# The merge of four scan directions, moved from a stage of its own into the column scans

## The chip, the cores and the metric

The kernel runs on one core of one Trainium2 chip. The metric is the device time of one execution in microseconds. A core has TensorE (PE, matrix products; PEld is its weight loading), VectorE (DVE), ScalarE (ACT), GpSimd (POOL) and SyncE (SP), whose queue issues all DMAs of this kernel. TensorE writes to PSUM, eight banks of 2 KB a partition, and PSUM is read by VectorE and ScalarE.

## The reference

Two blocks follow each other on 8 images of 96 channels and 48x48 pixels. The first block, which the change is about:

```
x_proj       = x @ W_in                      # 96 -> 384: 192 for x_ssm, 192 for x_gate
x_2d         = silu(conv3x3_depthwise(x_ssm))             # 192 channels
B, C, delta  = x_2d @ W_sB, x_2d @ W_sC, softplus(x_2d @ W_sd)
h_t = exp(delta_t * A) * h_(t-1) + delta_t * B_t * x_t    # 16 states a channel, 48 steps
y_t = sum over states (C_t * h_t) + D * x_t               # the last term is the skip term
y1, y2: along each row, forward and backward; y3, y4: along each column
y_merged     = concat(y1, y2, y3, y4) @ W_merge + b_merge # 768 -> 192
out          = (y_merged * silu(x_gate)) @ W_out          # 192 -> 96
```

The second block does the like with one scan direction over its own order of tokens, a layer norm and a fused 1x1 convolution. All arithmetic of the merge is float32.

## The kernel before

The program is a row of stages, each a block with its own buffers and semaphores, and no stage begins before all engines have ended the one ahead: `row` (`bidir_block`, the row scans, with the first projection running inside as its guest), `col` (`bidir_block` without a guest), `merge` (`merge_block`), then `p2`, `seq` and `norm` for the second block.

A scan stage works on 48 tiles: 6 tiles for each of 8 images, a tile being 8 whole rows or columns of 48 steps. The 192 channels are taken in two halves of 96, so there are 96 half-steps; the first half of a tile is called even below and the second odd. In a half-step TensorE spreads the decays and the drives into PSUM in 12 fills (`fill`, lines 864 and 870), through two pairs of banks in turn; ScalarE empties each fill into `decay` (an Exp, line 946) or `drive` (a Copy, line 949); VectorE makes two scans over the half's 4704 columns, the forward one into `ahead` (line 988) and the backward one in place in `drive` (line 994). `reduce` (line 884) multiplies the scanned states with C in three groups of 32 matmul records for each direction, ScalarE copies the result (line 929) and SP stores it to `y` in DRAM. `drive` and `decay` have two buffers, `ahead` has one.

Order on an engine is the program's order: each engine runs `step` for half-step after half-step (`pipeline`, line 77), and a wait holds all that is behind it. TensorE's step of half-step q issues fill n, and between fills the reductions of earlier ones: the backward scan of q-2 after fills 1, 3 and 5, the forward scan of q-1 after fills 7, 9 and 11. So TensorE does the first half of its step while VectorE makes the forward scan of q-1, and the second half while it makes the backward scan of q-1. The forward scan of q waits for all fills of q as emptied and for the forward reduction of q-1. GpSimd builds C's block diagonal, `c_diag`, in four operations a tile (line 835); they wait for the reductions of the tile two before, and the forward reduction of the tile waits for them.

SP's step of a tile stores the results of the tile three before (line 790), then loads C (line 797) and 34 pieces of operands (lines 806 to 813), each behind waits on the buffers' last use.

`merge_block` goes over 48 tiles of 384 tokens (8 rows of an image) in row order, so a tile needs the column results of its whole image. A tile: load `y` (1152 KB), the activations `xact` and the input rows; 18 transposes of `y_in` in three pairs (line 1490), each pair read by VectorE, which adds the skip term (line 1529); two gate products and their Silu (lines 1475, 1557); 12 products with `w_merge` (line 1502); bias and gate in two operations of VectorE (line 1539); two products with `w_out` (line 1511), a copy (line 1564) and the store to `x_mid`. Its buffers are double or triple and all eight PSUM banks are in use.

Of the kernel before, what the change touches and what calls it, by code (L numbers as in the profile page):

```python
# [22 lines left out]
F32 = mybir.dt.float32  # L23
BF16 = mybir.dt.bfloat16
ALU = mybir.AluOpType
# [51 lines left out]
def pipeline(eng, body, per_trip, trips, depth):  # L77

    total = per_trip * trips
    for trip in range(PEELED):  # L80
        for place in range(per_trip):
            body(Stage(trip, place, per_trip, total))
    with eng.Fori(PEELED, trips) as trip:
# [592 lines left out]
def bidir_block(nc, ctx, tag, kind, a_log, consts, scratch, first_dir, operands, project=None):  # L676
# [50 lines left out]
    if project:  # L727
        guest = Projection(nc, ctx, tag + "_p", *project, consts, scratch, ahead[:].rearrange("p c t -> p (c t)"))
    else:
        guest = None  # L730
    LEAD = 3 if guest else 0
# [37 lines left out]
    def _(sp):  # L769
# [7 lines left out]
        def step(s):  # L777
            if guest:
# [13 lines left out]
            if at := s.at(LEAD):  # L792
# [5 lines left out]
                if guest:  # L798
# [16 lines left out]
        pipeline(sp, step, CHUNKS, IMAGES, LEAD + 3)  # L815
# [6 lines left out]
    def _(pool):  # L822
        pool.wait_ge(c_loaded, 16 * (2 + SEQ))
        if guest:
# [18 lines left out]
    def _(pe):  # L843
# [66 lines left out]
        pipeline(pe, step, 4, TILES // 2, HOST + 2)  # L910

    @block.scalar
    def _(act):
# [3 lines left out]
        act.wait_ge(zeroed, ZEROED)  # L917

# [13 lines left out]
        def step(s):  # L932
# [4 lines left out]
            for n in range(FILLS):  # L937
# [18 lines left out]
                if guest:  # L956
                    guest.scalar(act, s, n)

        pipeline(act, step, 4, TILES // 2, HOST + 2)

    @block.vector
    def _(dve):
# [8 lines left out]
        if guest:  # L971
            guest.vector_start(dve)
            dve.wait_ge(guest.w_done, 1)
# [23 lines left out]
        pipeline(dve, step, 4, TILES // 2, HOST)  # L997
# [382 lines left out]
def merge_block(nc, ctx, tag, x_dram, weights, consts, scratch, x_next):  # L1380


    def sb(name, shape, dtype=F32):
        return ctx.enter_context(nc.sbuf_tensor(f"{tag}_{name}", shape, dtype))

    def ps(name, shape):
        return ctx.enter_context(nc.psum_tensor(f"{tag}_{name}", shape, F32))

    sem, clear = named_semaphores(nc, ctx, tag)

    DIRS = 4
    BLOCKS = DIRS * DI // 128
    PAIRS = BLOCKS // 2
    w_merge = sb("w_merge", [128, BLOCKS, DI])
    b_merge = sb("b_merge", [HD, 2])
    w_gate = sb("w_gate", [CM, DI])
    w_out = sb("w_out", [HD, 2, CM])
    skip = sb("skip", [128, PAIRS])  # L1400
    ident = sb("ident", [128, 128])
    y_in = sb("y_in", [128, 3, SUBS, DIRS * DI])
    xs = sb("xs", [CM, 3, SEQ * PADDED])
    xact = sb("xact", [128, 3, PAIRS, CH])
    gate = sb("gate", [HD, 2, 2, CH])
    y_t = sb("y_t", [128, 2, 2, PAIRS, CH])
    gated = sb("gated", [HD, 2, 2, CH])
    out_sb = sb("out_sb", [CM, 2, SEQ * PADDED])
    p_tr = [ps(f"p_tr{i}", [128, 2, 512]) for i in range(2)]
    p_m = ps("p_m", [HD, 2, 512])  # L1410
    p_g = ps("p_g", [HD, 512])
    p_o = ps("p_o", [CM, 512])

    w_loaded = sem("w_loaded")
    loaded = [sem(f"loaded{i}") for i in range(3)]
    gate_ready = sem("gate_ready")
    gate_done = sem("gate_done")
    tr_ready = sem("tr_ready")
    skipped = sem("skipped")
    merged = sem("merged")  # L1420
    gated_done = sem("gated_done")
    out_ready = sem("out_ready")
    out_done = sem("out_done")
    stored = [sem(f"stored{i}") for i in range(2)]
    WEIGHTS = 6
    X_PIECES = ((0, 0, 0, 128), (1, 0, 128, 64), (1, 64, 0, 64), (2, 0, 64, 128))
    LOADS = 1 + len(X_PIECES) + 1
    DEPTH = 4
    edges_set = sem("edges_set")

    ctx.callback(clear)
    block = ctx.enter_context(nc.Block())

    @block.sync
    def _(sp):
        for to, of in ((w_merge[:], weights["w_merge"].rearrange("(k p) m -> p k m", p=128)),
                       (b_merge[:], weights["b_merge"]),
                       (w_gate[:], weights["w_in"][:, DI:]),
                       (w_out[:], weights["w_out"].rearrange("(h p) m -> p h m", p=HD)),
                       (skip[:], weights["skip_blocks"]),  # L1440
                       (ident[:], consts["ident"])):
            sp.dma_start(to, of).then_inc(w_loaded, 16)

        def step(s):
            if at := s.at(0):
                g, k, b = at
                r, done = k % 3, loaded[k % 3]
                if since(g, 3):
                    sp.wait_ge(skipped, PAIRS * (g - 2))
                x_of = scratch["xact"].rearrange("b k h p t -> b k (h p) t")  # L1450
                for pair, part, ch, n in X_PIECES:
# [531 lines left out]
```

## Time and profile before

| | |
|---|---|
| median of 3 runs | 7571.19 us (7570.3 to 7582.04) |
| profiled execution, its time and its span | 7574.27 us, 7572.5 us |
| mean granted TensorE clock | 0.861 |
| busy share of the span: PE, DVE, ACT, POOL | 75%, 81%, 61%, 26% |
| DMA moved | 584.36 MB, 77 GB/s over the span |

A granted clock of 1 is TensorE at 2.4 GHz and 0.5 at 1.2 GHz; a mean between them is a mix. In a timeline row the two numbers are start and length in microseconds, merged over the xcount; the bracket holds the idle time before and what ended it.

### The profile page before, as it was taken

How to read it: one execution, taken by the hardware profiler on the slowest of the kernel's cores; microseconds unless marked ns; L12 is line 12 of the kernel's file. 1: busy time of each engine (PE TensorE's matmuls, PEld its weight loads, DVE VectorE, ACT ScalarE, POOL GpSimd, SP SyncE). 2: the span in 40 equal slices, each digit the busy share in tenths (PEclk: the TensorE clock that was granted, in tenths of full speed). 3: DMA queues.
4: the chain of work that ended last, by engine and by line, in shares of the span. 5: the costliest groups of instructions: out<-in, count | busy, mean ns of one | idle time of the engine just before them, and what ended most of it. 6: DMA issues, size and time to landing. Idle time of an engine off the chain costs nothing. (4 is left out here: it accounts for less than half of the span.)

```text
span 7572.5 us, 178243 instructions
## 1 busy us (share of the span) xinstructions
PE 5674.2 (75%) x69896; PEld 3680.1 (49%) x69896; DVE 6134.5 (81%) x2272; ACT 4612.8 (61%) x6152; POOL 1939.5 (26%) x1025
## 2 busy tenths in 40 slices
PE   7888888888865666666666799899955555555687
PEld 5666666666643444444444455588832222222243
DVE  5999999999997999999999533233359999999654
ACT  5777777777755555555555211177756666666565
POOL 0000000000034888888888100011110000000000
PEclk8999999999987888888888899999967777777788
DMA  3444444444424333333333455334433333333344
GB/s 69 80 78 81 77 84 83 80 79 78 86 54 53 52 54 53 53 51 54 53 52 51 129 165 168 95 103 109 109 76 56 55 55 56 55 56 55 77 117 96
DMA packets 1156801, 584.36 MB, mean 77 GB/s; under 512 B 932337, under 2 KB 1109825, under 8 KB 1146881
## 3 DMA queue, kind: packets, MB, share of 16 engines
q1 hardware_dynamic: 1156096, 574.29, 38.4%
q8 instruction: 525, 8.60, 0.5%
q14 instruction: 180, 1.47, 0.1%
HBM read 363.16 MB, written 211.17 MB: 76 GB/s over the span
## 5 line engine op out<-in xcount | busy, mean ns | idle before, releaser
L835 POOL TENSOR_TENSOR c_diag<-col_c_raw,col_mask 128x96 f32<-128x96 f32 x192 | 1555.3, 8128 | 411.9 <-PE col_p_y L884 333.1
L988 DVE TENSOR_TENSOR_SCAN col_ahead<-col_decay,col_drive 128x4704 f32<-128x4704 f32 x96 | 965.0, 10052 | 33.0 <-ACT col_drive L949 33.0
L1350 DVE TENSOR_TENSOR_SCAN seq_inputs<-seq_decay,seq_inputs 128x1568 f32<-128x1568 f32 x288 | 984.1, 3417 | 3.2
L994 DVE TENSOR_TENSOR_SCAN col_drive<-col_decay,col_drive 128x4704 f32<-128x4704 f32 x96 | 955.9, 9957 | 3.3
L994 DVE TENSOR_TENSOR_SCAN row_drive<-row_decay,row_drive 128x4704 f32<-128x4704 f32 x96 | 957.2, 9970 | 0.2
L988 DVE TENSOR_TENSOR_SCAN row_ahead<-row_decay,row_drive 128x4704 f32<-128x4704 f32 x96 | 954.6, 9944 | 0.0
L946 ACT ACTIVATE col_decay<-col_p_fill,col_neg_a 128x768 f32<-128x768 f32 x576 | 555.2, 1031 | 437.1 <-DVE col_drive L994 375.5
L949 ACT ACTIVATE col_drive<-col_p_fill 128x768 f32<-128x768 f32 x576 | 512.0, 934 | 392.8 <-PE col_p_fill L870 386.5
L946 ACT ACTIVATE row_decay<-row_p_fill,row_neg_a 128x768 f32<-128x768 f32 x576 | 570.6, 1014 | 278.1 <-PE row_p_fill L864 253.0
L1289 ACT ACTIVATE seq_inputs<-seq_p_fill 128x768 f32<-128x768 f32 x576 | 527.3, 915 | 306.6 <-DVE seq_inputs L1350 158.6
L884 PE MATMUL col_p_y<-col_ahead,c_diag 128*32 128x96 f32 x9216 | 458.0, 353 | 312.8 <-DVE col_ahead L988 162.2
L835 POOL TENSOR_TENSOR c_diag<-row_c_raw,row_mask 128x96 f32<-128x96 f32 x192 | 156.2, 842 | 2052.7 <-PE row_p_y L884 1971.3
L1292 ACT ACTIVATE seq_decay<-seq_decay 128x768 f32<-128x768 f32 x576 | 556.5, 966 | 182.1 <-DVE seq_decay L1331 173.2
L884 PE MATMUL col_p_y<-col_drive,c_diag 128*32 128x96 f32 x9216 | 458.7, 353 | 275.8 <-DVE col_drive L994 273.1
L1186 PE MATMUL seq_p_fill<-u_rows,b_diag 48*128 48x96 bf16 x4608 | 242.9, 238 | 558.9 <-DVE seq_decay L1331 558.9
L949 ACT ACTIVATE row_drive<-row_p_fill 128x768 f32<-128x768 f32 x576 | 519.9, 942 | 172.4 <-PE row_p_fill L870 170.1
L1331 DVE TENSOR_TENSOR seq_decay<-seq_p_fill,seq_neg_a 128x768 f32<-128x768 f32 x576 | 521.1, 946 | 38.0 <-PE seq_p_fill L1180 25.3
L529 PE MATMUL row_p_bank<-row_p_w_conv,row_p_x_var 96*128 96x192 f32 (+1 forms) x2592 | 527.3, 348 | 31.2 <-DVE row_p_w_conv L651 22.7
L884 PEld LDWEIGHTS col_p_y<-col_drive,c_diag 128*32 128x32 f32 x9216 | 325.5, 135 | 389.7 <-DVE col_drive L994 287.6
L884 PEld LDWEIGHTS col_p_y<-col_ahead,c_diag 128*32 128x32 f32 x9216 | 324.8, 134 | 370.8 <-issue 164.0
L1186 PEld LDWEIGHTS seq_p_fill<-u_rows,b_diag 48*128 48x128 bf16 x4608 | 140.7, 109 | 725.3 <-DVE seq_decay L1331 694.3
L529 PEld LDWEIGHTS row_p_bank<-row_p_w_conv,row_p_x_var 96*128 96x128 f32 (+1 forms) x2592 | 431.2, 196 | 105.5 <-issue 81.4
(162 smaller groups left out, 9598.1 us busy)
## 6 DMA issues: line engine op xcount, KB each, us to landing
u_rows<-rec_dram SPq DMA_DIRECT2D x1152, 72.0 KB
merge_y_in<-y_dram SPq DMA_DIRECT2D x48, 1152.0 KB, 5.6
rec_dram<-row_p_rec SPq DMA_DIRECT2D x48, 972.0 KB, 5.5
dt_rows<-rec_dram SPq DMA_DIRECT2D x576, 72.0 KB
u_rows<-u_seq_dram SPq DMA_DIRECT2D x576, 72.0 KB
y_dram<-row_y_sb SPq DMA_DIRECT2D x288, 96.0 KB, 2.2
y_dram<-col_y_sb SPq DMA_DIRECT2D x288, 96.0 KB, 2.2
b_diag<-rec_dram SPq DMA_DIRECT2D x1536, 4.5 KB
```

What stands on the lines that cost most here:

```text
L529: mm = pe.matmul(self.bank[:, sub // 2, sub % 2 * 256:sub % 2 * 256 + DI], self.x_var[0:rows, dx, at:at + 128], self.w_conv[0:rows, tap, : ...
L835: c = pool.tensor_tensor(c_diag[k][:, j::4, j * SEQ:(j + 1) * SEQ], c_raw[k][:, j::4].unsqueeze(2).broadcast_to([128, STEPS // 4, SEQ]), m ...
L884: mm = pe.matmul(p_y[d][32 * col:32 * col + 32, one * HD:(one + 1) * HD], c_diag[par][:, t, :], state[:, :, 1 + t], start=(j == 0), stop=( ...
L946: act.activation(place_of(decay[h], group), pieces(p_fill[n % RING]), ACT.Exp, scale=neg_a[:, 0:1]).then_inc(decay_out, 1)
L949: act.activation(place_of(drive[h], group), pieces(p_fill[n % RING]), ACT.Copy).then_inc(drive_out, 1)
L988: dve.tensor_tensor_scan(flat(ahead[:]), flat(decay[h][:]), flat(drive[h][:]), 0.0, ALU.mult, ALU.add).then_inc(scanned[0], 1)
L994: dve.tensor_tensor_scan(flat(drive[h][:])[:, back], flat(decay[h][:])[:, back], flat(drive[h][:])[:, back], 0.0, ALU.mult, ALU.add).then_ ...
L1186: mm = pe.matmul(bank[:, half, t * HD:(t + 1) * HD], b_diag[par][k_rows, t0 + t, :], u_rows[par][k_rows, t0 + t, ch], start=True, stop=True)
L1289: act.activation(place_of(to, n), pieces(p_fill[n % RING]), ACT.Copy).then_inc(drive_out, 1)
L1292: act.activation(place_of(decay[h], n), place_of(decay[h], n), ACT.Exp).then_inc(decay_done, 1)
L1331: dve.tensor_tensor(dst, src, by, ALU.mult).then_inc(decay_out, 1)
L1350: v = dve.tensor_tensor_scan(tile, flat(decay[h][:, third * HD // 3:(third + 1) * HD // 3, :]), tile, 0.0, ALU.mult, ALU.add)
```

## The change

The stage `merge` is gone; a guest class `Merge` does its work inside the column stage, as the projection does in the row stage. Merge tile g is loaded in column tile g+8 and worked on in half-steps 16+2g (even: gate products, transposes, the first four products) and 17+2g (odd: one product after each fill), with the output product in half-step 18+2g. The guest has one PSUM buffer of two banks and single buffers but for `xact`. The skip term is no longer added by VectorE while PSUM is emptied: as D x (W1+W2+W3+W4) it is four more products a tile, with a weight computed once; the transposes are emptied by copies on ScalarE. The weights of the guest are loaded at the start of the column stage, and the loops have five trips in front instead of two, and 18 half-steps behind them.

```
+class Merge:
...
+    SHARES = BLOCKS + 2
...
+    LOAD_AT = 8
+    STORE_AT = 10
+    BEGIN = 16
+    LAGS = BEGIN + 2
...
+    def sync_load(self, sp, g, k, b, par, y_stored, per_tile):
+        if k == 0:
+            for stored in y_stored:
+                sp.wait_ge(stored, per_tile * 3 * (b + 1))
+        if since(g, 1):
+            sp.wait_ge(self.tr_ready, g * 2 + g)
+            sp.wait_ge(self.gate_done, g)
+        sp.dma_start(self.xs[:], self.x_dram[b, :, (k * SEQ + 1) * PADDED:((k + 1) * SEQ + 1) * PADDED]).then_inc(self.x_loaded, 16)
+        if since(g, 2):
+            sp.wait_ge(self.merged, g - 1)
+        sp.dma_start(self.xact[:, par], self.scratch["xact"][b, k].rearrange("h p t -> p h t")).then_inc(self.xact_loaded[par], 16)
+        sp.dma_start(self.y_in[:], self.scratch["y"].rearrange("(b k s p) e -> b k p s e", b=IMAGES, k=CHUNKS, s=SUBS)[b, k]).then_inc(self.y_loaded, 16)
...
+    def tensor(self, pe, s, n):
+        cur, old = s.at(self.BEGIN), s.at(self.BEGIN + 2)
+        if old and old[1] % 2 == 0 and n == 2:
+            g = 2 * old[2] + old[1] // 2
+            pe.wait_ge(self.gated_done, g + 1)
+            for h in range(2):
+                mm = pe.matmul(self.bank[0:CM, 0, 0:CH], self.w_out[:, h, :], self.gated[:, h, :], start=(h == 0), stop=(h == 1))
+            mm.then_inc(self.out_ready, 1)
...
+        if cur[1] % 2 == 0:
+            if n == 2:
...
+                self.gate_half(pe, 1)
+            if n == 4:
+                if since(g, 1):
+                    pe.wait_ge(self.out_done, g)
+                self.gate_half(pe, 0)
+            if n in (7, 9, 11):
+                pair = (n - 7) // 2
+                if pair == 0:
+                    pe.wait_ge(self.gate_done, g + 1)
+                    pe.wait_ge(self.y_loaded, 16 * (g + 1))
+                else:
+                    pe.wait_ge(self.tr_copied, self.PAIRS * g + pair)
...
+                        mm = pe.transpose(self.bank[:, half, sub * 128:(sub + 1) * 128], self.y_in[:, sub, at:at + 128], self.ident[:])
+                mm.then_inc(self.tr_ready, 1)
+            if n == 12:
+                pe.wait_ge(self.tr_copied, self.PAIRS * (g + 1))
+                pe.wait_ge(self.xact_loaded[par], 16 * (cur[2] + 1))
+                for share in range(4):
+                    self.share(pe, par, share)
+        elif n < 12:
+            mm = self.share(pe, par, 4 + n)
+            if n == 11:
+                mm.then_inc(self.merged, 1)
+
+    def scalar(self, act, s, n):
+        cur, old = s.at(self.BEGIN), s.at(self.BEGIN + 2)
+        if old and old[1] % 2 == 0 and n == 3:
...
+            act.activation(self.out_sb[:].rearrange("p (r w) -> p r w", w=PADDED)[:, :, 1:1 + WW],
+                           self.bank[0:CM, 0, 0:CH].rearrange("p (r w) -> p r w", w=WW), ACT.Copy).then_inc(self.out_done, 1)
+        if cur and cur[1] % 2 == 0:
+            g = 2 * cur[2] + cur[1] // 2
+            if n == 5:
+                act.wait_ge(self.gate_ready, 2 * g + 2)
+                act.activation(self.gate[:], self.bank[0:HD, :, 0:CH], ACT.Silu).then_inc(self.gate_done, 1)
+                act.preload_act_table_set("natural_log_exp_and_others")
+            if n in (8, 10, 12):
+                pair = (n - 8) // 2
+                act.wait_ge(self.tr_ready, self.PAIRS * g + pair + 1)
...
+                act.activation(self.y_t[:, :, pair, :], self.bank[:, :, 0:CH], ACT.Copy).then_inc(self.tr_copied, 1)
...
+    def vector_before(self, dve, s):
+        old = s.at(self.BEGIN + 1)
+        if old and old[1] % 2 == 0:
+            g = 2 * old[2] + old[1] // 2
+            dve.wait_ge(self.merged, g + 1)
+            for m in range(2):
+                v = dve.scalar_tensor_tensor(self.gated[:, m, :], self.bank[0:HD, m, 0:CH], self.b_merge[:, m:m + 1], self.gate[:, m, :], ALU.add, ALU.mult)
+            v.then_inc(self.gated_done, 1)
...
 def bidir_block(...)
...
+    DEPTH = Merge.LAGS if merge else 2 * LEAD + 2
+    LOOP = -(-DEPTH // 4)
...
+            if merge:
+                if at := s.at(Merge.LOAD_AT):
+                    guest.sync_load(sp, *at, at[1] % 2, y_stored, 16 * SETS * DIRS)
+                if at := s.at(Merge.STORE_AT):
+                    guest.sync_store(sp, *at)
...
-def merge_block(nc, ctx, tag, x_dram, weights, consts, scratch, x_next):
...
-        bidir_block(nc, ctx, "col", "col", first["a_log"], consts, scratch, 2, operands)
-    with ExitStack() as ctx:
-        merge_block(nc, ctx, "merge", ins["x"], first, consts, scratch, x_mid)
+        bidir_block(nc, ctx, "col", "col", first["a_log"], consts, scratch, 2, operands, merge=(ins["x"], x_mid, first))
```

The guest's hooks stand after each fill and its reductions on TensorE and ScalarE (n is the fill's number, 12 the place behind the last), and ahead of the forward scan on VectorE.

## Rows read from the trace of the kernel before

**Rows 1.** Stretches: length; busy PE, PEld, DVE, ACT, POOL; clock, DMA share, GB/s.

```profile
200.00:2200.00 2000.00, 1764.76 (x25664) 1232.24 (x25662) 1935.12 (x352) 1523.34 (x2064) 126.24 (x178) 0.96 0.43 80
2313.80:4224.00 1910.20, 1251.58 (x24026) 833.03 (x24028) 1906.88 (x192) 1086.70 (x1330) 1552.64 (x184) 0.83 0.37 51
4254.80:4850.80 596.00, 594.36 (x2400) 339.88 (x2398) 196.48 (x240) 71.38 (x145) 0.00 (x0) 1.00 0.51 162
```

**Rows 2.** Line 988 alone: length least, median, most in ns; first and last start.

```profile
L988 DVE TENSOR_TENSOR_SCAN col_ahead<-col_decay,col_drive x96: 9930/10056/10058, 2313.8 to 4210.3; 128x4704 f32<-128x4704 f32 x96
```

**Rows 3.** Timeline, one half-step of the column stage: start, length, instruction.

```profile
4180.41 9.96 DVE L994 TENSOR_TENSOR_SCAN col_drive<-col_decay,col_drive 128x4704 f32<-128x4704 f32 x1
4180.43 1.60 PE L884 MATMUL col_p_y<-col_ahead,c_diag 128*32 128x96 f32 x32 [3.33 <-DVE col_ahead L988]
...
4184.90 1.57 PE L884 MATMUL col_p_y<-col_ahead,c_diag 128*32 128x96 f32 x32
```

**Rows 4.** Timeline, the ends of the column stage and of the merge stage.

```profile
4220.22 9.96 DVE L994 TENSOR_TENSOR_SCAN col_drive<-col_decay,col_drive 128x4704 f32<-128x4704 f32 x1
...
4850.29 0.49 ACT L1564 ACTIVATE merge_out_sb<-merge_p_o 96x384 f32<-96x384 f32 x1 [1.68 <-PE merge_p_o L1511]
...
4854.28 0.10 POOL L404 MEMSET p_zero<- 128x1 f32 x1 [663.75 <-POOLq L100]
```

**Rows 5.** Timeline of TensorE, the row stage: a reduction, a guest product, a fill.

```profile
1182.10 1.60 PE L884 MATMUL row_p_y<-row_drive,c_diag 128*32 128x96 f32 x32
...
1183.63 1.25 PE L529 MATMUL row_p_bank<-row_p_w_conv,row_p_x_var 96*128 96x192 f32 x6
...
1186.26 0.34 PE L870 MATMUL row_p_fill<-u_rows,b_diag 48*128 48x96 bf16 x8
...
1186.53 1.58 PE L884 MATMUL row_p_y<-row_ahead,c_diag 128*32 128x96 f32 x32
```

**Rows 6.** Timeline of TensorE, the merge stage: products of one tile.

```profile
4533.91 7.90 PE L1502 MATMUL merge_p_m<-merge_y_t,merge_w_merge 128*96 128x384 f32 x24
...
4541.65 1.46 PE L1511 MATMUL merge_p_o<-merge_gated,merge_w_out 96*96 96x384 f32 x4
```

**Rows 7.** Lines: group, count; busy us, mean ns of one; idle before. Merge work.

```profile
L1490 PE MATMUL merge_p_tr<-merge_ident,merge_y_in 128*128 128x128 f32 x864 | 112.9, 276 | 0.0
L1539 DVE SCALAR_TENSOR_TENSOR merge_gated<-merge_p_m,merge_b_merge,merge_gate 96x384 f32<-96x384 f32 x96 | 54.6, 609 | 330.3 <-PE merge_p_m L1502 330.3
L1564 ACT ACTIVATE merge_out_sb<-merge_p_o 96x384 f32<-96x384 f32 x48 | 23.4, 487 | 437.9 <-PE merge_p_o L1511 437.9
```

**Rows 8.** Lines of ScalarE: the column stage's, and a copy of 768 columns.

```profile
L946 ACT ACTIVATE col_decay<-col_p_fill,col_neg_a 128x768 f32<-128x768 f32 x576 | 555.2, 1031 | 437.1 <-DVE col_drive L994 375.5 <-PE col_p_fill L864 60.5
...
L949 ACT ACTIVATE col_drive<-col_p_fill 128x768 f32<-128x768 f32 x576 | 512.0, 934 | 392.8 <-PE col_p_fill L870 386.5
...
L929 ACT ACTIVATE col_y_sb<-col_p_y 128x288 f32<-128x288 f32 x192 | 76.7, 400 | 27.0 <-PE col_p_y L884 27.0
...
L601 ACT ACTIVATE row_p_x_cm<-row_p_bank 96x768 f32<-96x768 f32 x48 | 38.1, 794 | 0.0
```

**Rows 9.** Timeline of ScalarE, the row stage: a Silu between two table loads.

```profile
1202.71 1.28 ACT L594 ACT_TABLE_LOAD   x1
...
1204.01 0.66 ACT L594 ACTIVATE row_p_x_tm<-row_p_bank 128x576 f32<-128x576 f32 x1
1204.68 1.28 ACT L595 ACT_TABLE_LOAD   x1
```

**Rows 10.** Waits of SP's queue: us in total, times, longest.

```profile
SPq L790 <- ACT col_y_sb L929: 485.6, 80, 26.9
```

**Rows 11.** DMA issues: tensor, count, KB each, median us to landing.

```profile
merge_y_in<-y_dram SPq DMA_DIRECT2D x48, 1152.0 KB, 5.6
```

**Rows 12.** Lines of GpSimd: `c_diag` in the column stage and in the row stage.

```profile
L835 POOL TENSOR_TENSOR c_diag<-col_c_raw,col_mask 128x96 f32<-128x96 f32 x192 | 1555.3, 8128 | 411.9 <-PE col_p_y L884 333.1 <-DMA col_c_raw<-c_col_dram 78.8
...
L835 POOL TENSOR_TENSOR c_diag<-row_c_raw,row_mask 128x96 f32<-128x96 f32 x192 | 156.2, 842 | 2052.7 <-PE row_p_y L884 1971.3
```

More of the change, by code:

```diff
@@ L74, with pipeline @@
 PEELED = 2
-def pipeline(eng, body, per_trip, trips, depth):
+def pipeline(eng, body, per_trip, trips, depth, peeled=PEELED):
     total = per_trip * trips
-    for trip in range(PEELED):
+    for trip in range(peeled):
         for place in range(per_trip):
             body(Stage(trip, place, per_trip, total))
-    with eng.Fori(PEELED, trips) as trip:
+    with eng.Fori(peeled, trips) as trip:
         for place in range(per_trip):
@@ L679, in sb, with bidir_block @@
+def bidir_block(nc, ctx, tag, kind, a_log, consts, scratch, first_dir, operands, project=None, merge=None):
     def sb(name, shape, dtype=F32):
@@ L728, in bidir_block @@
         guest = Projection(nc, ctx, tag + "_p", *project, consts, scratch, ahead[:].rearrange("p c t -> p (c t)"))
+    elif merge:
+        guest = Merge(nc, ctx, tag + "_m", *merge, consts, scratch, ahead[:].rearrange("p c t -> p (c t)"))
     else:
         guest = None
-    LEAD = 3 if guest else 0
+    LEAD = 3 if project else 0
+    DEPTH = Merge.LAGS if merge else 2 * LEAD + 2
+    LOOP = -(-DEPTH // 4)
     HOST = 2 * LEAD
@@ L777, in step @@
         def step(s):
-            if guest:
+            if project:
                 if at := s.at(3):
@@ L813, in step @@
                         sp.dma_start(b_diag[par][at_:at_ + NCOMBO * SEQ - SEQ + 1:SEQ, :, s_ * NS:(s_ + 1) * NS], b_view(b, k, s_, ts)).then_inc(done, 16)
-        pipeline(sp, step, CHUNKS, IMAGES, LEAD + 3)
+            if merge:
[3 more added lines that the diff above has]
+                    guest.sync_store(sp, *at)
+        pipeline(sp, step, CHUNKS, IMAGES, Merge.STORE_AT if merge else LEAD + 3)
         if guest:
@@ L823, in _ @@
         pool.wait_ge(c_loaded, 16 * (2 + SEQ))
-        if guest:
+        if project:
             for tile in b_diag + c_diag:
@@ L908, in step @@
                 guest.tensor(pe, s, FILLS)
-        pipeline(pe, step, 4, TILES // 2, HOST + 2)
+        pipeline(pe, step, 4, TILES // 2, DEPTH, max(PEELED, LOOP))
     @block.scalar
@@ L917, in _ @@
         act.wait_ge(zeroed, ZEROED)
+        if merge:
+            act.wait_ge(guest.edges_set, 1)
         def pieces(bank):
@@ L957, in step @@
                     guest.scalar(act, s, n)
-        pipeline(act, step, 4, TILES // 2, HOST + 2)
+            if guest:
+                guest.scalar(act, s, FILLS)
+        pipeline(act, step, 4, TILES // 2, DEPTH, max(PEELED, LOOP))
     @block.vector
@@ L972, in _ @@
             guest.vector_start(dve)
-            dve.wait_ge(guest.w_done, 1)
+            if project:
+                dve.wait_ge(guest.w_done, 1)
+            else:
+                dve.wait_ge(guest.w_step, 5)
         def flat(tile):
@@ L995, in step @@
                                        ALU.mult, ALU.add).then_inc(scanned[1], 1)
-        pipeline(dve, step, 4, TILES // 2, HOST)
+        pipeline(dve, step, 4, TILES // 2, DEPTH, max(PEELED, LOOP))
 def scan_block(nc, ctx, tag, kind, a_log, consts, scratch, y_out, first_dir, operands):
@@ L1961 @@
         "first_w_merge": first("W_merge"), "first_b_merge": halves(first("b_merge")), "first_w_out": first("W_out"),
[L1962 removed]
+        "first_a_log": first("A_log"), "first_skip": halves(first("D")),
         "second_w_in": second("in_proj_w").T, "second_conv_w": second("conv_w").reshape(DI, TAPS).T, "second_conv_b": second("conv_b"),
```

267 lines of the change are left out of this document (101 added, 166 removed).

## The prediction

> **What bounds the kernel now.** I read the table of stretches first [rows 1]. In the column stage VectorE is busy 1906.9 of 1910.2 us, TensorE 1251.6 at a granted clock of 0.83. In the merge stage TensorE is busy 594.4 of 596.0 us at clock 1.00, 12.4 us a tile for 48 tiles, and VectorE 196.5. So two stages stand one behind the other, bound by different engines. The source view of the forward scan [rows 2] gives the column stage's beat: 96 starts from 2313.8 to 4210.3 us, 1896.5/95 = 19.96 us a half-step, 39.9 us a tile, which is the two scans (10.06 and 9.96) end to end. In the timeline of a half-step [rows 3] the three reductions that wait for a scan are over at 4184.90 + 1.57 = 4186.47, 6.1 us after the next scan began, and TensorE had stood idle 3.3 us before them: the room for a guest. The timeline at the ends [rows 4] tells what a separate merge costs: the last scan ends at 4220.22 + 9.96 = 4230.2, the next block's first instruction is at 4854.3, so 624.1 us lie behind the last scan. The chain of waits ends in the last stage, which the change leaves alone; I take it as shifted whole.
>
> **The change part by part.** Unit costs, start to start where rows allow. A group of 32 reduction records takes 1183.63 - 1182.10 = 1.53 us, a fill 1186.53 - 1186.26 = 0.27 [rows 5]. One float32 product over 384 columns takes (4541.65 - 4533.91)/12 = 0.645 [rows 6]; gate, output and skip products have the same columns and are taken alike. A transpose takes 112.9/864 = 0.13, six 0.78 [rows 7]. On ScalarE a decay takes 1.0, a drive 0.93, a result copy 0.40, a copy of 768 columns 0.79 [rows 8]; a table load 1.28 and the Silu of 576 columns 0.66, so some 0.85 for 768 [rows 9]. The gating pair on VectorE takes 2 x 0.61 = 1.2 [rows 7].
>
> (1) Removed: the 624.1 us behind the last scan, which hold the load of weights, the pipeline's fill and two stage boundaries as well. VectorE's 141.8 us of skip work go too, off every path here.
>
> (2) The loop. Merge tiles 0 to 39 run in half-steps 16 to 95; the first 8 column tiles keep 39.9 us. TensorE then has in an even half-step 12 x 0.27 + 6 x 1.53 + (2 output + 2 gate + 4 merge) x 0.645 + 3 x 0.78 = 19.9 us, in an odd one 3.2 + 9.2 + 12 x 0.645 = 20.2, so 40.1 a tile; VectorE 39.9 + 1.2 = 41.2. As sums they fit, but the order does not let them. I follow one tile.
>
> Even half-step, second half, with time 0 where the forward scan ends. The reduction and six transposes end at 2.4, fills 8 and 9 and the second reduction at 4.4. The second transposes wait for ScalarE, which must first do drive 8 (from 2.8), the result copy and the guest's copy: 2.8 + 0.95 + 0.40 + 0.79 = 4.95. They end at 5.8, fills and the third reduction at 7.9. The third transposes wait for drives 9 and 10 and a copy, to 8.1, and end at 8.9; drive 11 and the third copy end at 9.9, and the four products at 12.6. The backward scan ended at 9.96, so TensorE begins the odd half-step 2.6 us late. That step is solid work: 2.6 + 20.2 = 22.8 us after VectorE began its 20.0 us of scans. Only then is the merge sum whole. VectorE's gating pair waits for it (22.8 + 0.2 for the crossing), and behind that pair in VectorE's queue stands the next forward scan, so every later fill, reduction and store waits too: 23.0 + 1.2 = 24.2 us for a half-step of 20.0. The following even step has some 2 us of slack in its first half: ScalarE's output copy, two table loads and Silu (0.49 + 2.56 + 0.85 = 3.9 us [rows 7, 9]) end 2 us into the second half, where drive 8 does not need them earlier. So 44.2 us a tile. I add 0.3 for stretches at the lower clock, as the row stage has them with a guest at 0.96 [rows 1]: 44.5, that is 4.6 more than before, x 40 = +183 us.
> Bounds: VectorE alone gives 41.2 (+51 us); TensorE at the column stage's clock, 40.1 x 0.96/0.83 = 46.4, plus 1.9 of the waits above, gives 48.3 (+335). I take the walk, nearer to the row stage, whose guest keeps TensorE as full (1764.8 of 2000).
>
> (3) The tail. The last 8 merge tiles need scans that have just ended, so they run alone behind the last scan, one after another through the single buffers. Tile 40 is begun under the last scans; its odd products and the last reduction, 12 x 0.645 + 3 x 1.53, and the gating are done 14.2 us after them. A tile alone: two output products 1.3, copy 0.5, gate product 0.65, table load 1.28, Silu 0.85, the second load beyond the first transposes 0.3, three times transposes and copy 4.7, 16 products 10.3, gating 1.2: 21.1, and eight crossings of 0.2: 22.7. The load of y, 5.6 us [rows 11], goes out when the transposes of the tile before are done and lies under its products. Seven tiles 159 us, the last output 2.0, store and boundary as now 4854.28 - 4850.78 = 3.5 [rows 4]: 178.7 us. Bounds for one tile: 12.4 + 4 x 0.645 = 15.0 if its parts overlapped as in the old stage, 26 if its TensorE part ran at the column stage's clock (+3).
>
> (4) The start. Eight weight DMAs go out on SP ahead of the first tile's loads, some 0.45 us of issue each: +3.6 us. The five small operations that form the skip weight fall while VectorE waits for the first fills.
>
> (5) SP. Four more DMAs a tile, 1.8 us of issue. In the column stage SP waits 485.6 us, 10.1 a tile, for result copies [rows 10], so they fit, and the new load's wait (transposes of the tile before) falls after the next tile's loads are issued. If that room were gone, operands would come late; the nearest price is those 1.8 us, 72 over 40 tiles. I take 0.
>
> Sum: 7574.3 - 624.1 + 178.7 + 183 + 3.6 = 7315.5 against the profiled execution; that ran 3.1 us above the median of the runs, so 7312 us.
>
> **A rule against it.** In the rows a Silu starts 0.02 us after its load has ended, and the load back 0.01 us after the Silu [rows 9]. The Trainium skill (ScalarE: Activation LUTs, What ACT_TABLE_LOAD costs) puts 1.38 us of drain on top of the load at each change of set, 2.66 us in all. By that figure the sum would be some 95 us higher, an estimate from that page. The trace of before speaks against it.
>
> **The rivals.** (a) VectorE's beat holds: TensorE gets ahead where I have it late, a tile takes 41.2: 7312 - 132 = 7180. For it: both sums are below that. Against: the odd step has no gap to catch up in.
> (b) A table change costs ScalarE more than its row, say one load's length again (1.28). The drives and copies of the even step end 2.6 us later, TensorE some 1.8 later: 40 x 1.8 + 7 x 2.6 = +90: 7402. Against: the starts just named.
> (c) The clock stays where the column stage has it: 48.3 a tile: 7312 + 152 = 7464. Against: it is 0.96 and 1.00 in the two stages where TensorE is full [rows 1].
> (d) Slower than before: `c_diag` comes a scan late. Each of GpSimd's four operations takes 8.1 us where scans lie end to end, and 0.84 where VectorE has short work between them [rows 12], so they seem to get through only between scans. They begin when the odd step's backward reduction is done. Now that is 6 us into a forward scan; in my walk it is 2.6 + 9.5 = 12 us, past its end. With one operation at each scan's end the fourth then comes at the end of the scan behind which the forward reduction needs it. From 0.3 us more on, TensorE, then the next scan, stand a whole scan: +10 us a tile, 7312 + 400 = 7712. Against: VectorE's wait and gating pair leave a gap of 4 us in each tile, enough for all four. The Trainium skill (SBUF — State Buffer, SBUF: two separate sides) lets GpSimd be shut out only by operations with two inputs in SBUF or a two-port mode; the gating pair reads PSUM. The two rows agree with it as far as they go.
> (e) Nothing changes, since the tail and late steps eat all of the gain: it would need 445.4/40 = 11 us a tile, beyond any bound above but (d).
>
> **How the numbers follow.** Forecast 0.61, with its own range 7260 to 7365 (a tile 43.2 to 45.8); (a) 0.16, (b) 0.06, (c) 0.12, (d) 0.04, (e) 0.01. The range reaches a part into (a) and to (b): 7215 to 7420. Within 0.2% (15 us), about what a measurement of this kernel can tell from no change, lies only (e). Faster 0.95, same 0.01, slower 0.04.
>
> **What would show it.** Right: a column stage with forward scans 88 to 89 us apart over four half-steps once the guest runs, with the added wait ahead of every second forward scan and named after the merge products; TensorE over 90% busy there at a clock of 0.95 or more; after the last scan 8 merge tiles in some 180 us; GpSimd's busy time in the stage well under half of 1555 us. Wrong: an even beat of 20.6 us (a), forward reductions that wait for `c_diag` (d), ScalarE gaps around the Silu (b), tail tiles well off 23 us.

## The result and the profile after

The changed kernel takes 7500.62 us (7489.42 to 7512.22, three runs) against 7571.19: a ratio of 0.9903, 95% interval 0.9875 to 0.993. So it is faster by 71 us, 1%, where 7312 was forecast, faster by 259. The direction was right, the size was not, and the time lies outside the range (7215 to 7420).

The table splits the two profiled executions (7574.27 and 7512.22 us) at the points that the prediction used.

| stretch | before | after | difference | forecast |
|---|---|---|---|---|
| to the start of the last row scan | 2253.0 | 2268.1 | +15.1 | 0 |
| from there to the first column scan | 60.8 | 68.4 | +7.6 | +3.6 |
| first to end of last column scan | 1916.4 | 2271.9 | +355.5 | +183 |
| end of last column scan to the next block | 624.1 | 190.1 | -434.0 | -445.4 |
| the rest | 2720.0 | 2713.8 | -6.2 | 0 |

The first and the last line are stages that the change leaves alone. Their code is the same in every kernel told of here, and the start of the last row scan lies between 2247 and 2272 us in the profiled executions, so they are spread between executions. The miss is the third line: 172 us in the loop.

The stretches of the kernel after, with the columns of [rows 1] (row stage, column stage with the guest, the part behind the last scan):

```profile
200.00:2200.00 2000.00, 1768.57 (x25518) 1237.72 (x25510) 1924.68 (x352) 1518.12 (x2056) 105.17 (x176) 0.95 0.44 80
2680.00:4588.00 1908.00, 1695.71 (x21939) 925.86 (x21942) 1592.51 (x236) 1160.93 (x1366) 281.56 (x152) 0.95 0.42 79
4608.40:4797.00 188.60, 144.91 (x534) 73.18 (x532) 9.11 (x16) 44.92 (x51) 0.00 (x0) 0.89 0.21 70
```

TensorE is busy 1695.7 of 1908.0 us, 89%, at a clock of 0.95, and VectorE only 1592.5. Neither is full: something makes them wait for each other. VectorE's groups in the stretch with the guest, 40 tiles, say where (count, then busy us and mean ns of one, then the idle time just ahead and what ended it):

```profile
L1197 DVE TENSOR_TENSOR_SCAN col_ahead<-col_decay,col_drive 128x4704 f32<-128x4704 f32 x78 | 775.6, 9944 | 97.7 <-ACT col_drive L1153 93.9 <-PE col_p_y L1086 3.8
...
L862 DVE SCALAR_TENSOR_TENSOR col_m_gated<-col_m_bank,col_m_b_merge,col_m_gate 96x384 f32<-96x384 f32 x80 | 45.5, 609 | 219.4 <-PE col_m_bank L772 219.4
```

VectorE waits in two places. Ahead of the gating pair (line 862) it waits 219.4 us for the merge products, 5.5 us a tile where the walk had 3.0. And ahead of 17 forward scans it waits 93.9 us for ScalarE's last drive, where the walk had nothing. The same view of GpSimd over the whole column stage, to be held against [rows 12]:

```profile
L1037 POOL TENSOR_TENSOR c_diag<-col_c_raw,col_mask 128x96 f32<-128x96 f32 x184 | 526.8, 2892 | 1682.2 <-PE col_p_y L1086 1682.2
```

GpSimd's operations, now that VectorE's scans no longer lie end to end, fell from 8128 to 2892 ns each (184 of the 192 lie in this stretch).

One trip of TensorE's loop is four half-steps, two tiles. This is the timeline of one, from the end of the trip before (start, length, instruction, idle time before it and what ended it):

```profile
4289.36 0.89 PE L772 MATMUL col_m_bank<-col_m_xact,col_m_w_skip 96*96 96x384 f32 x2
...
4290.28 1.14 DVE L862 SCALAR_TENSOR_TENSOR col_m_gated<-col_m_bank,col_m_b_merge,col_m_gate 96x384 f32<-96x384 f32 x2 [5.38 <-PE col_m_bank L772]
...
4291.34 9.94 DVE L1197 TENSOR_TENSOR_SCAN col_ahead<-col_decay,col_drive 128x4704 f32<-128x4704 f32 x1
...
4293.09 0.51 PE L1066 MATMUL col_p_fill<-dt_rows,col_spread 24*128 24x384 bf16 x4 [2.85 <-issue]
...
4296.56 1.60 PE L1086 MATMUL col_p_y<-col_drive,c_diag 128*32 128x96 f32 x32 [2.97 <-issue]
...
4298.52 2.56 PE L785 MATMUL col_m_bank<-col_m_gated,col_m_w_out 96*96 96x384 f32 x4
...
4316.63 9.96 DVE L1197 TENSOR_TENSOR_SCAN col_ahead<-col_decay,col_drive 128x4704 f32<-128x4704 f32 x1 [5.35 <-ACT col_drive L1153]
...
4342.64 1.14 DVE L862 SCALAR_TENSOR_TENSOR col_m_gated<-col_m_bank,col_m_b_merge,col_m_gate 96x384 f32<-96x384 f32 x2 [6.05 <-PE col_m_bank L772]
```

TensorE's last product of the odd half-step starts at 4289.36. Then it stands still twice, 2.85 us ahead of the first fill and 2.97 us ahead of the first reduction ("issue": no semaphore event of the profile ended it). Behind the first halt the granted clock falls to 0.50, TensorE's level of 1.2 GHz, as it does behind each of the 18 jumps of this loop, and the output products in that stretch take 2.56 us instead of the 1.46 of [rows 6]. The stretch, and what follows it up to the end of the odd half-step (columns as in [rows 1]):

```profile
4293.80:4300.60 6.80, 4.04 (x38) 2.35 (x39) 6.80 (x1) 2.80 (x4) 0.00 (x0) 0.50 0.32 44
4300.60:4342.50 41.90, 39.26 (x522) 21.45 (x520) 30.56 (x4) 26.50 (x31) 6.89 (x4) 1.00 0.37 78
```

The forward scan of the even half-step comes 5.35 us late, though it is named after ScalarE: ScalarE got its fills late, as the first experiment shows. In the odd half-step that follows there is no such halt, and the gating pair still waits 6.05 us.

The halt stands where the loop jumps back. The control instructions of line 83, the loop itself, in the column stage (least, median, most in ns), first of the kernel after, then of the kernel before:

```profile
L83 PEldq COMPARE_BRANCH  x19: 83/3673/4502, 2815.2 to 4585.4; - x19
...
L83 ACTq COMPARE_BRANCH  x19: 40/45/45, 2814.9 to 4585.1; - x19
```

```profile
L83 PEldq COMPARE_BRANCH  x22: 83/3826/4103, 2528.2 to 4205.4; - x22
...
L83 DVEq COMPARE_BRANCH  x22: 50/56/67, 2543.2 to 4220.3; - x22
```

And in the timeline of TensorE before, just behind such a jump:

```profile
4129.69 0.82 PE L864 MATMUL col_p_fill<-dt_rows,col_spread 24*128 24x384 bf16 x4 [2.99 <-issue]
```

A jump takes ScalarE 45 ns and TensorE 3.7 us. It was there before the change too, 3.8 us, and showed as one gap of 2.99 us ahead of a fill; I had read the timeline of a half-step without a jump [rows 3].

### The profile page after: what moved, and what is told of

It is laid out like the page before. It is cut to its first block and busy times, and to the rows that moved or that the text cites. A ratio compares the mean times of both kernels' runs of the same rounds, so it can differ in the third digit from the quotient of the medians.

```text
span 7510.4 us, 178392 instructions
## 1 busy us (share of the span) xinstructions
PE 5920.8 (79%) x70280; PEld 3673.7 (49%) x70280; DVE 5987.2 (80%) x2133; ACT 4870.0 (65%) x6344; POOL 902.4 (12%) x1025
## 5 line engine op out<-in xcount | busy, mean ns | idle before, releaser
L1150 ACT ACTIVATE col_decay<-col_p_fill,col_neg_a 128x768 f32<-128x768 f32 x576 | 578.1, 1025 | 604.8 <-PE col_p_fill L1066 532.8
L1037 POOL TENSOR_TENSOR c_diag<-col_c_raw,col_mask 128x96 f32<-128x96 f32 x192 | 530.3, 2791 | 1767.6 <-PE col_p_y L1086 1682.2
L769 PE MATMUL col_m_bank<-col_m_y_t,col_m_w_merge 128*96 128x384 f32 x1152 | 473.3, 522 | 44.8 <-ACT col_m_y_t L843 44.8
L1086 PE MATMUL row_p_y<-row_drive,c_diag 128*32 128x96 f32 x9216 | 454.6, 352 | 30.0 <-DVE row_drive L1203 30.0
L1086 PE MATMUL row_p_y<-row_ahead,c_diag 128*32 128x96 f32 x9216 | 455.7, 353 | 24.0 <-DVE row_ahead L1197 13.4
```

Source lines behind the costliest of these rows:

```text
L769: mm = pe.matmul(to, self.w_merge[:, j, m * HD:(m + 1) * HD], self.y_t[:, j // self.PAIRS, j % self.PAIRS, :], start=(j == 0), stop=False)
L1037: c = pool.tensor_tensor(c_diag[k][:, j::4, j * SEQ:(j + 1) * SEQ], c_raw[k][:, j::4].unsqueeze(2).broadcast_to([128, STEPS // 4, SEQ]), m ...
L1086: mm = pe.matmul(p_y[d][32 * col:32 * col + 32, one * HD:(one + 1) * HD], c_diag[par][:, t, :], state[:, :, 1 + t], start=(j == 0), stop=( ...
L1150: act.activation(place_of(decay[h], group), pieces(p_fill[n % RING]), ACT.Exp, scale=neg_a[:, 0:1]).then_inc(decay_out, 1)
```

## The experiments

Theory A: the loop's jump on TensorE stops a tile in two by some 6 us. Theory B: a product that stands alone behind a fill costs more than one in a stream, so the odd half-step is longer than I had it. Theory C, the rival: ScalarE, whom the second wait names, is late by its table loads, Silu and copies.

**TensorE's column loop written out.** `pipeline` runs all 24 trips as straight code where `peeled` reaches their number:

```
-        pipeline(pe, step, 4, TILES // 2, DEPTH, max(PEELED, LOOP))
+        pipeline(pe, step, 4, TILES // 2, DEPTH, TILES // 2 if merge else max(PEELED, LOOP))
```

> TensorE's part of the column stage is written out without a loop; all else is as in the changed kernel (7500.6 us). Theory A, the loop branch: in the changed kernel the tiles whose even half-step begins with TensorE's branch are some 52 us apart by their gating pairs, the others 45.9. Without a branch all are 45.4 to 46.3, so 18 trips x 6.4 = 115 us go: 7385, and the wait of the even forward scan for ScalarE's last drive (93.9 us in the trips) is gone. Theory C, ScalarE: that wait is named after ScalarE, so it is the two table loads, the Silu and four more copies that make the drives late; then the wait stays and so does the time, 7480 to 7520.

Measured: 7378.09 us, ratio to the kernel before 0.9747 (0.9729 to 0.9764). VectorE's groups in the tiles with the guest:

```profile
L1201 DVE TENSOR_TENSOR_SCAN col_ahead<-col_decay,col_drive 128x4704 f32<-128x4704 f32 x78 | 775.1, 9937 | 0.0
L866 DVE SCALAR_TENSOR_TENSOR col_m_gated<-col_m_bank,col_m_b_merge,col_m_gate 96x384 f32<-96x384 f32 x77 | 43.9, 608 | 189.7 <-PE col_m_bank L776 189.7
```

The forward scans' wait is gone to the last tenth, with ScalarE's work as it was. 39 tiles from gating pair to gating pair take 45.70 us each, after the change 48.90. So the loop costs 122.5 us, 6.8 for each of its 18 jumps: the two halts (5.8 in the trip above), and the lower clock behind them, which made the output products 1.1 us longer there. Without the loop those take 1.53 us in every tile, and the clock of the stretch is 0.99 instead of 0.95:

```profile
2680.00:4440.00 1760.00, 1649.11 (x21613) 901.87 (x21617) 1572.19 (x232) 1150.01 (x1350) 305.57 (x152) 0.99 0.44 85
```

Theory C falls.

**The products of the odd half-step in groups of four.**

```
-        elif n < 12:
-            mm = self.share(pe, par, 4 + n)
+        elif n in (3, 7, 11):
+            for share in range(n - 3, n + 1):
+                mm = self.share(pe, par, 4 + share)
```

> The twelve products of the odd half-step stand in three groups of four, after fills 3, 7 and 11, where they stood one behind each fill. The last stands where it stood. Theory B: a product alone between two bf16 pieces of work takes 0.82 us from its start to the next instruction's, in a stream 0.645; nine of twelve get into a stream, 9 x 0.175 = 1.6 us a tile, and since the gating pair and the scan wait for the last of them, 40 x 1.6 = 63 us and 8 x 1.6 behind the scans: 7425. Rival: 0.82 is only how the record is drawn, and the odd step is bound by something else: 7490 to 7510.

Measured: 7401.88 us, 0.9774 (0.9754 to 0.9794): 98.7 us less than the changed kernel, 23 more than expected for the theory (which had 76 with the tail). The surplus is in the jump:

```profile
4019.40 1.46 PE L772 MATMUL col_m_bank<-col_m_xact,col_m_w_skip 96*96 96x384 f32 x4
4021.62 0.53 PE L1067 MATMUL col_p_fill<-dt_rows,col_spread 24*128 24x384 bf16 x4 [0.77 <-issue]
4024.85 1.60 PE L1087 MATMUL col_p_y<-col_drive,c_diag 128*32 128x96 f32 x32 [2.70 <-issue]
```

The first halt is 0.77 us instead of 2.85. With four products in a row at the end of the trip, TensorE still has work while its sequencer jumps. The second halt stays.

**Only the last group, and only the first two.** These two take that apart, one with the group ahead of the jump and one without.

> In the changed kernel only the last four products of the odd half-step, those just ahead of the loop's branch, stand in one group; the other eight stay single behind their fills, and the loop stays. Cover: three products get into the stream, 3 x 0.175 x 48 = 25 us, and the branch is issued while 2.7 us of products are left instead of 0.8, so some 1.9 us of it go in each of 18 trips, 34 us: 7500.6 - 59 = 7441. Rival, only the stream counts: 7476.

> The counterpart: the first eight products of the odd half-step in two groups of four, the last four single, the loop left. Six products get into the stream, 6 x 0.175 x 48 = 50 us, and the branch is uncovered as it was: 7450. Rival, grouping makes 99 us in proportion to its products: 66 us, 7435.

Measured: 7448.53 us (ratio 0.9834, 0.9818 to 0.9851) with the last group, 7450.43 (0.9843, 0.9822 to 0.9863) with the first two. So the three products that the last group brings into the stream, with the cover, are worth as much as the six of the first two. The waits of the trips say why (total us, times, longest; line 1066 or 1067 is the fill behind the jump, 1086 or 1087 the first reduction), in the kernel after, with the last group, and with the first two:

```profile
PE col_p_y L1086 <- issue: 57.9, 18, 7.3
PE col_p_fill L1066 <- issue: 35.1, 16, 2.8
```

```profile
PE col_p_y L1087 <- issue: 58.4, 17, 6.9
...
PE col_p_fill L1067 <- issue: 9.9, 17, 1.2
```

```profile
PE col_p_y L1087 <- issue: 62.1, 17, 7.7
...
PE col_p_fill L1067 <- issue: 35.0, 17, 2.8
```

The first halt is 2.2 us on the mean after the change, 0.6 behind a group, 2.1 behind single products. The second, 3.2, 3.4 and 3.7, does not shrink with the group. Together the two runs give back 52 + 50 us, the three groups at once 99.

**Both edits.**

> Both edits at once: TensorE's part of the column stage without a loop, and the odd step's products in three groups of four. Alone the first gave 7500.6 - 7378.1 = 122.5 us, the second 98.7, which is 36 more than its nine shorter products explain. Theory A and B with cover: the branch costs less where a stream of products is still being worked off while TensorE's sequencer jumps, so part of the second edit's gain was the branch's own; without a branch the grouping is worth 9 x 0.175 x 40 = 63 us at most: 7378 - 63 = 7315. Rival, the two are independent and the grouping is worth 99 us by itself: 7279.

Measured: 7319.71 us, 0.9661 (0.9645 to 0.9677). This is the fastest kernel of the study, 181 us under the changed one and 256 under the kernel before. Without a jump the grouping is worth 58 us. The column stage, VectorE's groups and TensorE's stretch (columns as in [rows 1]):

```profile
L1202 DVE TENSOR_TENSOR_SCAN col_ahead<-col_decay,col_drive 128x4704 f32<-128x4704 f32 x78 | 775.2, 9938 | 0.0
L867 DVE SCALAR_TENSOR_TENSOR col_m_gated<-col_m_bank,col_m_b_merge,col_m_gate 96x384 f32<-96x384 f32 x76 | 43.3, 609 | 134.5 <-PE col_m_bank L776 134.5
```

```profile
2680.00:4400.00 1720.00, 1594.92 (x21792) 928.34 (x21790) 1582.78 (x232) 1126.71 (x1357) 358.96 (x152) 0.99 0.45 87
```

The gating pair waits 134.5/38 = 3.5 us, and a tile takes 44.39 us.

**The kernel before with its column loop written out**, to see whether the jump cost anything there. The edit is the first one, on the kernel before.

> The kernel before, with TensorE's part of its column stage written out without a loop, and no other edit. Theory A with cover: the branch takes 3.8 us there too, but TensorE stands idle for as long in each half-step and VectorE waits 33 us for ScalarE in the whole stage: 7569 as it is, 7535 at the least. Rival: loops cost the same in both kernels, so 22 trips give back 22 x 6 = 130 us here as well: 7440.

Measured: 7574.79 us, ratio 0.9997 (0.9987 to 1.0006). In the kernel before the same jump is free: VectorE's forward scans wait 34.3 us in the whole column stage without it, 33.0 with it.

```profile
L992 DVE TENSOR_TENSOR_SCAN col_ahead<-col_decay,col_drive 128x4704 f32<-128x4704 f32 x96 | 965.0, 10052 | 34.3 <-ACT col_drive L953 34.3
```

**Without the Silu and its table loads.**

```
-                act.activation(..., ACT.Silu).then_inc(self.gate_done, 1)
-                act.preload_act_table_set("natural_log_exp_and_others")
+                act.activation(..., ACT.Copy).then_inc(self.gate_done, 1)
```

> The gate's Silu is a Copy and no table is loaded in the column stage, which leaves the Silu out of the computation. Theory C, ScalarE's table changes make the drives of the even half-step late: 2.56 us of loads a tile are gone and come off the wait of the even forward scan, 2.4 us a tile over 40 tiles and 2.56 for each of the last 8: 7500 - 96 - 20 = 7385. Theories A and B, TensorE is the bound: only the last 8 tiles, where all is in series, get shorter by 2.0 each, and up to 0.5 us a tile before: 7465 to 7485.

Measured: 7453.16 us, 0.9854 (0.9831 to 0.9877), 47 us less than the changed kernel: 12 us beyond what A and B gave it, 68 above what C gave. Between the profiled executions, 59 us apart, 16 lie ahead of the last row scan, in code that is the same; a tile takes 48.10 us, 0.80 less, 32 over 40 tiles; the part behind the last scan is 188.9 us, 1 less where I had expected 14.

```profile
L1196 DVE TENSOR_TENSOR_SCAN col_ahead<-col_decay,col_drive 128x4704 f32<-128x4704 f32 x78 | 775.6, 9944 | 72.0 <-ACT col_drive L1152 67.4 <-PE col_p_y L1085 4.6
L861 DVE SCALAR_TENSOR_TENSOR col_m_gated<-col_m_bank,col_m_b_merge,col_m_gate 96x384 f32<-96x384 f32 x78 | 44.4, 609 | 209.4 <-PE col_m_bank L772 209.4
```

The wait for the merge products is nearly untouched, and most of the wait named after ScalarE stays, with 2.56 us a tile less work on ScalarE. That the tail did not get shorter by 14 us, its rows explain in two parts. In the changed kernel most of the two loads lies beside TensorE's gate product and first transposes: from the start of the gate product to the end of the first copy a tile takes 4.92 us with the loads (4625.08 to 4630.00) and 4.25 without (4575.06 to 4579.31), so 0.7 us a tile were to be had, not 2.0. And all seven tiles now take 23.87 us at a mean clock of 0.86, while in the changed kernel two of the seven had the full clock (their rows stand below, with the tail).

**Without the four products of the skip term.** `share` is called only for the blocks, and the last one, behind fill 9, signals the sum.

> The four products of the skip term are left out, so the skip term is missing from the result; the other products stay at their places, the last now behind fill 9. Theories A and B, the odd half-step is solid work of TensorE that ends in the gating pair: 4 x 0.82 = 3.3 us a tile come off the wait ahead of the gating pair, 40 x 3.3 + 8 x 2.6 = 152 us: 7350. The wait of the even forward scan stays, since the branch is there. Theory C: the even step is the bound and gives nothing back; at most the 1 to 2 us of the gating wait that are beyond it: 7420 to 7460.

Measured: 7357.75 us, 0.9719 (0.97 to 0.9737), 143 us less, 9 short of the 152 of A and B. But the waits were not shared as expected:

```profile
L1198 DVE TENSOR_TENSOR_SCAN col_ahead<-col_decay,col_drive 128x4704 f32<-128x4704 f32 x78 | 776.2, 9951 | 186.8 <-ACT col_drive L1154 186.8
L863 DVE SCALAR_TENSOR_TENSOR col_m_gated<-col_m_bank,col_m_b_merge,col_m_gate 96x384 f32<-96x384 f32 x78 | 43.9, 603 | 11.1 <-PE col_m_bank L769 11.1
```

```profile
PE col_p_fill L1067 <- issue: 47.9, 17, 3.3
```

The wait ahead of the gating pair falls from 219.4 to 11.1 us, further than it should, and the forward scans wait 186.8, twice as long as they did. The two together fall from 317 to 198, 3.0 us a tile. One part of the shift is seen: the trip now ends in a reduction instead of a product, and the first halt grows from 2.2 to 2.8 us on the mean. Another is the clock, 0.93 over these tiles against 0.95 after the change: the output products behind the jump take 2.87 us in all 18 trips, where they took 2.31 on the mean. For the rest I can only argue that TensorE's trip sets the period, so that VectorE, when it waits less in one place, arrives earlier and waits in the other.

**The even half-step's guest work one fill earlier**, on top of both edits, to get TensorE into the odd half-step sooner:

> On top of both edits (7319.7 us) the even half-step's guest work is begun one fill earlier: output copy at fill 2, second gate product at fill 3, Silu at fill 4, transposes after fills 6, 8 and 10, their copies at 7, 9 and 11. My walk's first cause of the late odd step: the third transposes wait for ScalarE and the four products for the third copy, so TensorE enters the odd step 3.8 us after the forward scan has begun; begun earlier, the 0.9 us wait for the third copy and part of the 1.7 us before the first forward reduction go: 1 to 2 us a tile off the wait ahead of the gating pair, 40 to 80 us: 7240 to 7280. Rival: TensorE's sum of work is the bound (40.1 us plus 4 waits of which none is in this part), or ScalarE's table loads now delay the decays that TensorE's buffers need: 7310 to 7340.

Measured: 7336.63 us, 0.9688 (0.9672 to 0.9704), 17 us more than without it, with intervals that overlap. Of the 13 us between the two profiled executions 6 lie between the first and the last column scan and 8 ahead of the last row scan, in code that is the same. So the edit gains nothing: the wait ahead of the gating pair is 142.5 us over 39 tiles, 3.7 each against 3.5, and the gain of 40 to 80 us did not come. The time is the rival's; of its two reasons the rows bear on the second. TensorE now waits in the even half-step in two other places, for the Silu and for a decay behind it in ScalarE's queue:

```profile
3895.09 0.87 PE L815 MATMUL col_m_bank<-col_m_ident,col_m_y_in 128*128 128x128 f32 x6 [1.33 <-ACT col_m_gate L841]
...
3897.41 0.34 PE L1077 MATMUL col_p_fill<-u_rows,b_diag 48*128 48x96 bf16 x8 [1.44 <-ACT col_decay L1155]
```

## Why the prediction was wrong, step by step

**The term that failed: the loop, +183 us, measured +355.5.** Two things are missing in its walk.

TensorE's loop is the larger: without it the column scans of the profiled executions are 125.0 us shorter, of the 172.5 that were missed. The walk followed one tile as if each ran into the next; "the following even step has some 2 us of slack in its first half" was said of a step that, in one tile of two, begins with 5 to 6 us of standstill. No rival had it either. The rows that would have told were in the trace of before: a jump of 3.8 us on line 83, and once in four half-steps a gap that "issue" ends. I did not look at them since TensorE had 3.3 us of idle time in each half-step [rows 3], and the kernel before with the loop written out shows that there the jumps cost nothing; that this idle time hid them is the reading that fits. The change fills that idle time, and with it removes the cover of the jumps that lay in it. In the row stage, whose guest I took as the model, jumps of 3.3 to 3.9 us are hidden too: TensorE's fills behind them wait 0.7 us at the most, and VectorE's scans 0.1 us in the whole stretch of [rows 1].

The price of a product is the smaller. I took 0.645 us from a stream of 24 [rows 6] for products that stand alone. The timeline of TensorE in the odd half-step, after the change and with both edits:

```profile
4323.25 0.89 PE L769 MATMUL col_m_bank<-col_m_y_t,col_m_w_merge 128*96 128x384 f32 x2
4324.07 0.34 PE L1066 MATMUL col_p_fill<-dt_rows,col_spread 24*128 24x384 bf16 x2
4324.33 0.89 PE L772 MATMUL col_m_bank<-col_m_xact,col_m_w_skip 96*96 96x384 f32 x2
4325.15 0.34 PE L1066 MATMUL col_p_fill<-dt_rows,col_spread 24*128 24x384 bf16 x2
```

```profile
3900.00 1.53 PE L773 MATMUL col_m_bank<-col_m_y_t,col_m_w_merge 128*96 128x384 f32 x4
3901.37 1.46 PE L776 MATMUL col_m_bank<-col_m_xact,col_m_w_skip 96*96 96x384 f32 x4
3902.76 0.50 PE L1071 MATMUL col_p_fill<-dt_rows,col_spread 24*128 24x384 bf16 x4
```

From 4323.25 to 4324.07 is 0.82 us for one, from 3900.00 to 3902.76 is 2.76 for four, 0.69 each. The odd half-step from its first fill to the end of its last product is 4342.53 - 4320.40 = 22.1 us against the 20.2 of the sum. I had bound a tile from above by the column stage's clock (48.3), not by this. Grouping without a loop takes another 51.9 us off the column scans (58 off the whole time), so the two edits account for 176.9 of the 172.5 us.

With both removed the walk stands: the tile of 44.39 us against 44.5 forecast, a wait ahead of the gating pair of 3.5 against 3.0, no wait ahead of the even forward scan, and column scans longer than before by 178.6 us, against 183. That the whole time comes out so near, 7320 against 7312 us, is in part luck, as the tail is 12 us over its forecast there too and the stages that the change leaves alone ran 4 us shorter. So the mechanism (the gating pair behind solid work of TensorE, the next scan behind the gating pair) is as forecast; what made it dearer was time that TensorE lost at the loop's jumps and on products that stand alone.

**The tail, 178.7 us, measured 190.1.** The first gating pair began 14.15 us behind the last scan and was done 15.3 behind it, forecast 14.2. The seven others then took (4790.40 - 4622.52)/7 = 24.0 us each, not 22.7, and from the end of the last gating pair to the next block went 6.9 us instead of 5.5. The rows of one tile, and stretches of it (columns as in [rows 1]):

```profile
4631.84 1.54 PE L811 MATMUL col_m_bank<-col_m_ident,col_m_y_in 128*128 128x128 f32 x6 [0.90 <-ACT col_m_y_t L843]
...
4634.28 6.21 PE L769 MATMUL col_m_bank<-col_m_y_t,col_m_w_merge 128*96 128x384 f32 x12 [0.90 <-ACT col_m_y_t L843]
...
4641.62 4.04 PE L769 MATMUL col_m_bank<-col_m_y_t,col_m_w_merge 128*96 128x384 f32 x12
```

```profile
4631.80:4637.00 5.20, 4.26 (x11) 2.44 (x12) 0.00 (x0) 0.81 (x1) 0.00 (x0) 0.50 0.46 130
...
4641.60:4646.00 4.40, 4.40 (x15) 2.28 (x14) 0.00 (x0) 0.00 (x0) 0.00 (x0) 1.00 0.00 0
```

Six transposes take 1.54 us here and 0.88 in others of the same tail; the first 12 records of the products take 6.21 us, the same 12 of the other half 4.04. From 4631.8 the granted clock is 0.50, 1.2 GHz, after transposes that had waited for one copy after the other; within the products it is back at 1.00. Of the seven tiles two have the full clock throughout, and the others a stretch like this one. Two tiles from gating pair to gating pair:

```profile
4646.98:4668.68 21.70, 16.18 (x58) 8.19 (x58) 1.14 (x2) 6.29 (x7) 0.00 (x0) 1.00 0.25 82
4668.68:4694.29 25.61, 20.10 (x58) 10.19 (x58) 1.14 (x2) 6.29 (x7) 0.00 (x0) 0.80 0.22 70
```

The work is the same in both, so the clock is the term that I had left out here: at full clock a tile takes 1 us less than the forecast 22.7, and with the stretches at 1.2 GHz the seven are 1.3 us over it on the mean. The bound of 26 from above held this.

**The start, +3.6, measured +7.6.** The issue of the eight DMAs took from 2294.44 to 2298.57 us, 4.1, half a microsecond over the forecast; the rest I have not traced. All profiled executions with the guest took 65.8 to 68.4 us from the last row scan to the first column scan, the two without 60.8 and 62.1.

**SP and GpSimd.** SP cost nothing, as forecast: no engine waits for a DMA in the loop. Rival (d) did not come: GpSimd's busy time on the 192 operations fell from 1555 to 530 us and no reduction waits for `c_diag`. Rival (c) is out, the clock of the loop is 0.95. Rival (a) is out: a tile takes 48.9 us, and 44.39 even with both edits, not 41.2. Of rival (b), the Silu still starts 0.01 us after its load (the load at 4305.97 takes 1.28 us, the Silu starts at 4307.26), as in [rows 9]; the 1.38 us of drain that the Trainium skill (ScalarE: Activation LUTs, What ACT_TABLE_LOAD costs) puts there do not show in this trace either. What the loads and the Silu do cost the loop is the 0.8 us a tile of the run without them, 32 us of a miss of 172; without TensorE's jumps no scan in these tiles waits for ScalarE at all.

**The signs I had named.** Four half-steps took 97.8 us, not 88 to 89; TensorE was busy 89%, not over 90; the tail was 190 us, not 180. The wait named after the merge products ahead of every second forward scan was there, the clock was 0.95, and GpSimd's time was well under half.

## What to carry to other kernels

When work is moved into an engine's idle time, list what already lives there: here a loop's jump cost nothing while it lay under a wait, and 6.8 us once the wait was gone. Take the price of an instruction from rows in which its neighbours are of the same kind as they will be, not from a stream. Where TensorE's work will run alone, in short steps with waits between them, reckon with the lower clock: it was the miss of the tail's tiles here. And where a loop's jump must stay on an engine that is full, put its longest unbroken run of work right ahead of it, or write the loop out.

## What the runs showed of the hardware

The jump of TensorE's loop takes 3.3 to 4.5 us after the change, while the jumps of ScalarE, VectorE and GpSimd take 40 to 72 ns, and TensorE's own in the last stages of the program take 215 at the median, with trips of 132 to 502 matmul records. By the counts of the stretches above a trip of the column loop holds some 1100 matmul records on TensorE (21939 in 19.5 trips) and as many weight loads, 70 instructions on ScalarE and 12 on VectorE. The Trainium skill (Runtime: NRT & Kernel Launch, Instruction fetch mechanics) says that instructions are fetched ahead only in order, so that a jump to a place which is no longer held waits for a fetch. The trace agrees in that the long trip pays and the short ones don't; no run here changed the length of a trip. Behind the jump comes a second halt of 3 to 4 us, two fills later, which goes with the loop and does not shrink behind a group of products. In the column stage of the kernel before it is missing: there no wait in the 8 us behind the first halt is over 1.1 us. What ends it no row shows. Behind each jump TensorE's granted clock is 0.50 for a while, 6.8 us in the trip above. By a number of the Trainium skill (Advanced Engine Details and Errata, Control Flow Timing), some 108 ns for a compare-and-branch, the jumps would be 18 x 0.1 = 2 us of this kernel, an estimate from that page; the record of one jump is 3.7 us at the median here, and the loop costs 122.5 us.
